# Another order of work on every engine in a patch-token, attention and expert kernel

## What was changed

Only the list ORDER is replaced; no piece's instructions change except that there are 10 `keep` entries (80 dummy matmuls) in place of 23 (134). Read by engine, the parts that differ most are these.

```diff
  TensorE, dummies
- keep: 5 21 6 11 8 5 3 4 2 3 4 4 4 2 2 6 2 8 8 5 5 5 11
+ keep: 7 7 7 4 3 14 14 6 16 2
  TensorE, first norm and linear attention
- bb.0 keep.0.5 tok_turn.1 a_turn.0 keep.1.21 a_qk.0 a_turn.1 keep.2.6 a_turn.2 a_qk.1 a_qk.2 a_kv.0 keep.3.11 a_kv.1 a_turnq.0 a_kv.2 keep.4.8 kv_out.0
+ tok_turn.1 a_turn.0 cen.0 a_qk.0 a_turn.1 bb.0 a_turn.2 keep.1.7 a_qk.1 keep.2.7 a_qk.2 a_kv.0 a_kv.1 a_kv.2 a_turnq.0 kv_out.0
  VectorE, start
- prep_mask.0 prep_id.0 prep_ln1.0 prep_qk.0 wvo_copy.0 a_stats.0 prep_ffn.0 a_norm.0 bb_copy.0 scale.0 scale.1 scale.2 a_stats.1 a_stats.2 a_norm.1 scale.3 a_norm.2 a_r.0 scale.4
+ prep_ln1.0 a_stats.0 prep_qk.0 a_norm.0 a_stats.1 a_stats.2 wvo_copy.0 a_norm.1 scale.0 a_norm.2 a_r.0 a_n2.0 bb_copy.0 a_r.1 scale.1 scale.2 a_r.2 a_n2.1 scale.3
  VectorE, end of attention
- row_split.2 w_x2.0 w_norm.0 w_top.0 w_x2.1
+ row_split.2 scale.4 w_x2.0 scale.5 scale.6 scale.7 w_norm.0 w_x2.1
  ScalarE, attention
- exp.0.1 exp.0.2 y_copy.0 row_put.1 exp.1.0 exp.1.1 exp.1.2 exp.1.3 exp.1.4 exp.1.5 row_put.2 exp.2.0 w_rs.0 y_copy.1 exp.2.1 exp.2.2 w_fT.0 exp.2.3 exp.2.4 exp.2.5 exp.2.6 exp.2.7
+ exp.0.1 high.1 exp.0.2 row_put.1 y_copy.0 exp.1.0 exp.1.1 exp.1.2 exp.1.3 exp.1.4 high.2 exp.1.5 row_put.2 high.3 exp.2.0 exp.2.1 exp.2.2 w_rs.0 high.4 high.5 high.6 exp.2.3 exp.2.4 y_copy.1 exp.2.5 exp.2.6 high.7 exp.2.7
  TensorE, router and experts
- w_out.1 weigh.2.3 weigh.2.4 weigh.2.5 weigh.2.6 weigh.2.7 weigh.2.8 keep.17.8 w_out.2 keep.18.8 w_ft.1 keep.19.5 w_route.1 early.0 early.1 early.2 keep.20.5 w_ft.2 keep.21.5 w_route.2 hidden.0 hidden.1 hidden.2 hidden.3 keep.22.11 hidden.4
+ w_out.1 score.2.8 weigh.2.4 weigh.2.5 weigh.2.6 weigh.2.7 weigh.2.8 w_out.2 w_ft.0 keep.7.6 w_ft.1 w_route.0 keep.8.16 w_route.1 early.0 w_ft.2 early.1 keep.9.2 hidden.0 hidden.1 early.2 hidden.2 hidden.3 w_route.2 hidden.4
```

More of the change, by code:

```diff
@@ L103 @@
 ORDER = """
[L104 to L123, removed]
@@ L124 @@
-    gate.3 gate.4 silu.6 hidden.7 gate.5 silu.7 hidden.8 gate.6 silu.8 combine.0 gate.7 w_best.2 combine.1 combine.2 combine.3 combine.4 gate.8 weight.0
-    combine.5 combine.6 add.0 weight.1 hidden.9 silu.9 combine.7 gate.9 add.1 combine.8 hidden.10 weight.2 silu.10 hidden.11 add.2 silu.11 gate.10
-    combine.9 gate.11 combine.10 weight.3 combine.11 weight2.0
+    prep_ln1.0 keep.0.7 a_stats.0 prep_qk.0 tap.0 tok_copy.0 a_norm.0 tap2.0 tap.1 tok_turn.0 tap2.1 wvo.0 a_stats.1 a_stats.2 wvo_copy.0 a_norm.1 scale.0
@@ new lines @@
+    tok_turn.1 tok_place.0 a_turn.0 cen.0 a_qk.0 a_rstd.0 a_turn.1 tok_copy.1 tok_place.1 bb.0 a_norm.2 a_turn.2 a_xT.0 a_bias.0 keep.1.7 a_rstd.1
+    a_rstd.2 a_qk.1 a_r.0 a_n2.0 keep.2.7 a_square.0 bb_copy.0 a_qk.2 high.0 a_r.1 scale.1 scale.2 a_kv.0 a_r.2 a_kr.0 a_n2.1 a_kr.1 scale.3 prep_mask.0
+    a_fourth.0 a_kv.1 a_kv.2 kv_sum.0 a_kr.2 a_turnq.0 a_xT.1 a_n2.2 a_xT.2 a_square.1 a_square.2 kv_out.0 a_turnq.1 keep.3.4 prep_ffn.0 kv_end.0
+    a_fourth.1 a_bias.1 a_rq.0 b_mix.0 b_mix.1 a_turnq.2 b_turn.0 prep_id.0 keep.4.3 b_mix.2 b_turn.1 a_fourth.2 a_rq.1 kv_rsqrt.0 b_h1.0 b_rq.0 a_end.0
@@ new lines @@
+    b_hl.0 b_projk.0 a_q2.0 a_q2.1 a_rq.2 a_bias.2 a_end.1 a_q2.2 b_h1.1 b_stats.0 b_projq.0 b_hl.1 a_end.2 b_hT.0 b_rr.0 b_turn.2 b_rr.1 low.0 b_tab.0
+    keep.5.14 b_projk.1 b_rq.1 b_stats.1 b_hT.1 b_qs.0 b_rq.2 b_h1.2 b_rr.2 b_projq.1 b_projk.2 b_hqT.0 b_rqc.0 b_turnq.0 b_hl.2 b_tab.1 b_stats.2 b_hT.2
+    b_turnk.0 b_hqT.1 b_ropek.0 b_rqc.1 b_ropeq.0 b_tab.2 b_ropek.1 b_ropeq.1 b_qs.1 keep.6.14 b_putq.0 b_projq.2 b_va.0 b_putk.0 b_turnk.1 b_turnq.1
+    max.0.0 b_hqT.2 b_ropeq.2 max.1.0 b_rqc.2 b_ropek.2 max.2.0 own_d.0 b_va.1 low.1 b_turnk.2 low.2 row_max.0.0 b_qs.2 b_putk.1 max.3.0 b_putq.1
@@ new lines @@
+    row_max.1.0 max.4.0 b_putk.2 row_max.2.0 max.4.1 max.5.0 low.3 b_turnq.2 b_va.2 max.5.1 own_rs.0 b_putq.2 row_split.0 row_max.3.0 row_turn.0
+    row_max.4.0 row_put.0 row_max.4.1 row_max.5.0 row_max.5.1 max.6.0 max.6.1 max.7.0 score.0.0 max.7.1 score.0.1 exp.0.0 max.8.0 exp.0.1 score.0.2
+    weigh.0.0 low.4 r_init.0 row_turn.1 row_split.1 weigh.0.1 low.5 high.1 exp.0.2 row_max.6.0 weigh.0.2 score.1.0 row_put.1 row_max.6.1 score.1.1
+    y_copy.0 score.1.2 row_max.7.0 exp.1.0 max.8.1 row_max.7.1 score.1.3 score.1.4 score.1.5 max.8.2 exp.1.1 row_max.8.0 row_max.8.1 exp.1.2 w_out.0
@@ new lines @@
+    exp.1.3 weigh.1.0 exp.1.4 row_max.8.2 row_split.2 row_turn.2 scale.4 weigh.1.1 high.2 weigh.1.2 low.6 weigh.1.3 score.2.0 score.2.1 exp.1.5 row_put.2
+    low.7 score.2.2 high.3 score.2.3 w_x2.0 scale.5 score.2.4 exp.2.0 scale.6 w_exp.0 score.2.5 exp.2.1 exp.2.2 w_rs.0 score.2.6 score.2.7 weigh.1.4
+    scale.7 weigh.1.5 weigh.2.0 high.4 high.5 weigh.2.1 w_norm.0 weigh.2.2 high.6 weigh.2.3 r_init.1 exp.2.3 w_out.1 score.2.8 exp.2.4 weigh.2.4 w_x2.1
+    y_copy.1 weigh.2.5 weigh.2.6 exp.2.5 weigh.2.7 weigh.2.8 w_out.2 w_ft.0 r_init.2 keep.7.6 exp.2.6 w_norm.1 high.7 w_ft.1 w_route.0 w_x2.2 keep.8.16
@@ new lines @@
+    w_top.0 w_norm.2 w_route.1 exp.2.7 early.0 w_ft.2 exp.2.8 w_rs.1 y_copy.2 early.1 w_fT.0 keep.9.2 w_fT.1 w_rs.2 w_top.1 w_best.0 w_fT.2 silu.0
+    hidden.0 gate.0 hidden.1 early.2 silu.1 hidden.2 hidden.3 gate.1 silu.2 w_route.2 silu.3 gate.2 w_top.2 hidden.4 gate.3 silu.4 w_exp.1 hidden.5
+    w_best.1 silu.5 w_exp.2 hidden.6 combine.0 combine.1 add.0 silu.6 add.1 hidden.7 hidden.8 combine.2 gate.4 gate.5 combine.3 silu.7 gate.6 w_best.2
+    silu.8 combine.4 hidden.9 hidden.10 gate.7 combine.5 combine.6 weight.0 combine.7 silu.9 gate.8 gate.9 combine.8 weight.1 silu.10 hidden.11 gate.10
@@ L127 @@
+    combine.9 weight.2 gate.11 weight.3 silu.11 weight2.0 combine.10 add.2 combine.11
 """
```

## What the kernel has to compute

```python
h = tok(x, W)                         # patches of 16 along T, real FFT, times W: (2, 1024, 64)
h = concatenate([h, txt], axis=1)     # (2, 1152, 64)

n = layernorm(h)                      # first layer norm, then linear attention
q, k, v = split(n @ W_qkv + b_qkv)
q, k = q - mean(q), k - mean(k)
q2, k2 = q*q, k*k
k2 = l2norm(k2 / (sum(k2) + 1e-7), axis=tokens)
q2 = l2norm(q2 / (sum(q2) + 1e-7), axis=channels)
h = h + (v + q2 @ (k2.T @ v) / sqrt(N)) @ W_out + b_out

g = layernorm(h)                      # causal attention, 4 query heads, 2 key heads, rotary
a = rmsnorm(g, ln1_w)
y = softmax(mask(rope(a @ wq.T) @ rope(a @ wk.T).T / 4)) @ (a @ wv.T)
x2 = g + y @ wo.T

f = rmsnorm(x2, ln2_w)                # 8 experts, the best two, hidden width 170
w = top2(softmax(f @ router_w.T))
h = h + x2 + sum_e w[:, e] * ((silu(f @ w1[e].T) * (f @ w3[e].T)) @ w2[e].T)
```

## Baseline

| | |
|---|---|
| median of 3 runs | 112.76 us (112.69 to 114.2) |
| the profiled execution's own time | 112.5 us |
| span of its slowest core | 110.7 us |
| spans of the eight cores | 109.3, 100.0, 110.7, 110.6, 109.2, 110.3, 102.0, 102.2 us |
| busy: TensorE, weight loads, VectorE, ScalarE, GpSimd | 99.2, 77.2, 57.0, 43.3, 33.9 us |
| dummy matmuls | 134 |

### Its profile

One profiled execution on the slowest core, in us unless ns is written; L12 is line 12 of the kernel. 1 busy time (PEld: TensorE's weight loads), 2 busy tenths in 40 slices (PEclk: granted clock), 3 DMA queues, 4 the chain that ended last, 5 costly groups with the idle time before them and its releaser, 6 DMA issues.

```text
span 110.7 us, 1959 instructions; the slowest of 8 cores (100.0 to 110.7 us)
## 1 busy us (share of the span) xinstructions
PE 99.2 (90%) x687; PEld 77.2 (70%) x687; DVE 57.0 (52%) x247; ACT 43.3 (39%) x105; POOL 33.9 (31%) x67
## 2 busy tenths in 40 slices
PE   5866997923999999999999999999999999999990
PEld 2264765813999879999998786473345387999990
DVE  0020027529988011858376993387013864898462
ACT  4000011409577136243521534158495224990130
POOL 7500000203625009650835940001006107500840
PEclk9997599998555555555555555699999999999999
DMA  1999999832000000001000000000000000000001
GB/s 34 241 292 313 282 242 221 170 128 111 0 3 6 0 0 0 0 0 27 0 6 3 3 9 18 0 0 0 3 0 6 0 0 0 6 0 0 0 0 27
DMA packets 2073, 5.95 MB, mean 54 GB/s; under 512 B 1088, under 2 KB 1184, under 8 KB 1680
## 3 DMA queue, kind: packets, MB, share of 16 engines
q1 hardware_dynamic: 2064, 5.84, 20.0%
HBM read 5.61 MB, written 0.07 MB: 51 GB/s over the span
## 4 chain that ended last, share of the span: by engine, by line
PE 70%; DMA 17%; DVE 5%; SPq 4%; issue 1%; ACT 1%; DVEq 0%
DMA WR<-in_w_exp 17%; PE bank L1044 11%; PE bank L844 8%; PE bank L1114 6%; PE bank L1071 6%; PE bank L1009 5%; PE bank L1029 4%; PE bank L969 3%; PE bank L947 3%; PE bank L924 3%; PE bank L926 2%; PE bank L913 2%; PE bank L1050 2%; PE bank L933 2%; PE bank L993 2%; PE bank L956 2%
## 5 line engine op out<-in xcount | busy, mean ns | idle before, releaser
L844 PE MATMUL bank<-zeros 128*128 128x128 bf16 x134 | 15.2, 266 | 0.0
L1044 PE MATMUL bank<-PR,VA 128*33 128x384 f32 (+2 forms) x36 | 12.7, 481 | 0.0
L844 PEld LDWEIGHTS bank<-zeros 128*128 128x128 bf16 x134 | 10.7, 121 | 0.6 <-issue 0.2
L876 PE MATMUL bank<-X,G 128*64 128x256 f32 x64 | 9.0, 446 | 2.0 <-DMA X<-in_x 2.0
L717 DVE TENSOR_REDUCE MXC<-bank 128x1 f32<-128x512 f32 (+3 forms) x15 | 7.7, 550 | 5.1 <-PE bank L1009 4.1
L529 ACT ACTIVATE PR<-bank,bias 128x384 f32<-128x384 f32 (+2 forms) x18 | 8.4, 528 | 2.6 <-PE bank L1029 2.3
L876 PEld LDWEIGHTS bank<-X,G 128*64 128x64 f32 x64 | 6.1, 160 | 4.3 <-issue 2.3
L354 POOL TENSOR_TENSOR WL<-WR,WH 128x341 fp32r<-128x341 f32 x8 | 7.2, 923 | 3.6 <-ACT WH L450 3.6
L550 ACT ACTIVATE SI<-bank,bias 114x288 f32<-114x288 f32 (+1 forms) x12 | 5.7, 503 | 5.6 <-PE bank L1071 5.4
L1071 PE MATMUL bank<-FT,WH 128*114 128x288 f32 (+5 forms) x30 | 7.7, 294 | 0.0
L361 POOL TENSOR_TENSOR H<-H,BB 128x192 f32<-128x192 f32 x3 | 1.9, 618 | 18.7 <-DVE BB L607 16.7
(11 more groups left out here) (176 smaller groups left out, 213.4 us busy)
## 6 DMA issues: line engine op xcount, KB each, us to landing
X<-in_x SPq DMA_DIRECT2D x2, 1088.0 KB, 9.5
WR<-in_w_exp SPq DMA_DIRECT2D x2, 682.2 KB, 16.8
W<-in_w SPq DMA_DIRECT2D x1, 684.0 KB
cst<-in_consts SPq DMA_DIRECT2D x1, 452.0 KB, 12.1
small<-in_w_small SPq DMA_DIRECT2D x1, 403.0 KB, 14.1
Wt<-in_w_tok SPq DMA_DIRECT2D x1, 315.0 KB
HO<-H SPq DMA_DIRECT2D x3, 24.0 KB, 1.9
DO<-D SPq DMA_DIRECT2D x3, 24.0 KB, 1.9
```

Source lines behind the costliest of these rows:

```text
L844: pe.matmul(unread[:, 0:P], zeros[:, 0:P], zeros[:, 0:P], start=True, stop=True)
L876: ins = pe.matmul(dst[C * h:C * h + C, 0:half * NPATCH], G[:, i, :], X[:, b, q, half * h:half * h + half, j:j + NPATCH], start=(i == 0), s ...
L1044: pe.matmul(y[0:YROWS, q0:GW], VA[:, j, :], PR[:, u, q0:GW], start=(j == 0), stop=(j == GT * n + GT - 1)).then_inc(z["pv_done"], 1)
```

## Expected

Bounds: VectorE idle at the front until the expert weights land at 24.3 us, then TensorE, never idle at half clock from about 28 to 72 us. 112.8 - 3.2 - 2.4 - 0.6 + 0.2 = 106.8 us, between 102.0 and 111.5.

## Timing with the edit

The kernel now needs 3.9% less time.

| | before | after |
|---|---|---|
| median of 10 runs | 113.08 us | 108.84 us |
| ratio | | 0.961, 95% interval 0.954 to 0.968 |
| the profiled execution's own time | 112.5 us | 108.38 us |
| spans of the eight cores | 100.0 to 110.7 us | 103.3 to 106.6 us |
| busy on the slowest core: TensorE, VectorE, ScalarE, GpSimd | 99.2, 57.0, 43.3, 33.9 us | 94.2, 55.1, 42.9, 34.1 us |

The kernel is 3.9% faster. A ratio from so few is rough, so the argument rests on the marks read in the traces.

A forecast was written before the change was run, and what follows sets the result against it.

The forecast's parts named there:

- The main cause: Front, VectorE: statistics and norm of group 1 ahead of the first weight scaling start the next transpose about 3.2 us earlier.
- the forecast's second thought: Front, VectorE: the norm of group 2 still stands behind one scaling, ending near 24.7 us, and gains as much.
- The step on fewer dummies: Half-clock stretch, TensorE: 66 dummies before, 42 to 49 after, some 20 fewer at 0.12 us, 2.4 us less.
- The step on the 11 dummies between expert chunks: Last stretch, TensorE: 11 dummies between expert chunks go, 0.6 us less.
- The step on the late weight slices: Attention stretch: late scalings and casts move onto VectorE and ScalarE, which have room; 0.2 us against.
- The rival, the clock: Thinner TensorE may be granted less clock; 8 us of full-clock work at half gives 114.8 us; slower by over 2%: 0.09.

## Looking back

### Why the prediction was right, and where it was wrong

**The main cause was the one forecast.** In the old order VectorE scaled three slices of the expert weights, which land at 24.3 us, before it took the statistics of token groups 1 and 2, whose tokens were ready at 20 to 22 us. In the new order the statistics come first, and the time from the first scaling to the third transpose of the first norm falls from 4.5 to 1.1 us. That transpose starts at 25.65 instead of 28.91 us on the slowest core, the k-v products (keys times values, summed over the tokens) end at 36.5 instead of 39.5 us, and from there to the weighted values TensorE has no idle time to take the gain up. Putting just these three scalings back into the new kernel made its span 109.2 us instead of 105.9 (the old kernel's is 110.3), so this one place is worth 3.3 of the 4.4 us of span. The forecast had 3.2 us.

The size was met by the forecast's second thought. It worked 3.2 us out for the second transpose, which came 4.6 us earlier (22.95 instead of 27.57 us) and bounds nothing; the third, of which it said only that it gains as much, came 3.3 us earlier and sets the time. One scaling still stands ahead of the third group's norm, whose inputs were ready about 2 us before it, and TensorE waits 1.49 us for that norm on the slowest core: an estimate of what moving it too could still bring there, 0.3 to 1.8 us on the others. It was not tried.

**How it gets there was told too simply.** The forecast took the move on VectorE for the whole of it. With VectorE and ScalarE alone reordered at the start, the old kernel's span fell by 1.8 us (108.5 from 110.3). A fall of 3.4 us came only when TensorE's order, GpSimd's order (the keys ahead of a weight slice and bias additions, 0.70 us of TensorE's wait) and the dummies at the start went with it, and the weight slices did not come back elsewhere: with that start the old kernel's span was 106.9 us, and the ratio 0.973 (0.958 to 0.988).

**The step on fewer dummies was mis-sized.** It held that some 20 dummies fewer in the half-clock stretch bring 2.4 us. The price of one was a little high: 0.12 was taken, and taking dummies away brought 0.09 to 0.11 us each. The count was too high: from the third transpose to the first weighted values there are 60 before and 49 after, 11 fewer, and the six more that the forecast counted before fill a wait ahead of that transpose. Thinning the 60 to 49 in the old order brought about 1.1 us up to the first weighted values (0.2 in the k-v products, 0.85 behind them), less than half of what was put down. From the k-v products to the last output projection the new kernel has 14 fewer and gains 1.8 us; the dummies explain some 1.3 us of that, by the 0.09 us each, and the rest was not taken apart.

**The step on the 11 dummies between expert chunks was wrong.** They were put down for 0.6 us. With 10 fewer behind the last output projection, 7 of them between the chunks, the old kernel's time from there to the end stayed at 21.5 us: TensorE's waits there grew from 0.23 to 0.64 us, so a dummy only fills a wait. The new kernel needs 21.9 us. Six sums of its first expert pairs run back to back on GpSimd, and VectorE's last sums wait for them. VectorE's end on the slowest core before, then GpSimd's and VectorE's after:

```profile
107.00 0.66 DVE L806 SCALAR_TENSOR_TENSOR R<-bank,WA,R 96x64 f32<-96x64 f32 x3 [0.28 <-PE bank L1114]
108.02 0.66 DVE L806 SCALAR_TENSOR_TENSOR R<-bank,WA,R 96x64 f32<-96x64 f32 x3 [0.36 <-PE bank L1114]
...
98.94 4.05 POOL L425 TENSOR_TENSOR R<-R,YW 96x192 f32<-96x192 f32 x6 [4.52 <-DVE YW L791]
...
103.10 1.43 DVE L805 SCALAR_TENSOR_TENSOR R<-bank,WA,R 96x64 f32<-96x64 f32 x6 [1.09 <-POOL R L425]
```

In the old kernel the last sums waited 0.36 us for TensorE; in the new one they wait 1.09 us for GpSimd. From TensorE's last product to VectorE's last sum it is 0.70 us before and 1.3 us after, on every core. That GpSimd's sums could set the end was not considered.

**The step on the late weight slices missed the point.** They were charged 0.2 us, and no row shows a cost. What counts is where they do not stand: when the old kernel got the new start and its weight slices were put ahead of the attention, with six weight subtractions in a row on GpSimd beside the first row maxima, a cast of three columns on VectorE took 4.86 us in place of 0.17, TensorE waited 3.31 us, and all of the start's gain was gone (ratio 1.001). With the slices moved behind, during the exponentials, it was 0.973. The Trainium skill, "SBUF — State Buffer", section "SBUF: two separate sides", says that VectorE and GpSimd share a pair of ports as an exclusive lock, which a VectorE operation in a 2-port mode, or with two SBUF inputs against a GpSimd operation that reads SBUF, needs, and which whichever starts first holds for its whole instruction. The traces agree that the cast is held up, and differ in how long: it ended with the last of the six subtractions and not with the first. That the cast runs in such a mode no trace shows.

**The rival, the clock, was real and did not decide.** The fall did come earlier: on the slowest core the grant is 0.56 from 21 to 24 us after, while before it is still 1.00 up to 26 us. But the return came earlier too: full clock came back at about 71 us before and 69 us after on the slowest cores, both times 3 us after the first weighted values. The part that would have hurt lies elsewhere: with no dummies at all the new kernel's clock fell a second time, between 80 and 85 us, on all eight cores, and of 4.8 us gained up to the last output projection 3.1 were lost. The new kernel, with 24 dummies left in that stage, keeps clear of it: its grant is 1.00 from 84 to 92 us.

**The sum.** Forecast -3.2 -2.4 -0.6 +0.2 = -6.0 us; measured by stages -3.0 -1.8 +0.4 = -4.4 us of span, and -4.2 us in the medians. 106.8 us were forecast and 108.84 measured, inside the range of 102.0 to 111.5. The direction and the largest term came by the mechanism that was forecast. The sum was 1.6 us too large, 1.0 of it by the dummies between the expert chunks and what came in their place; and the 1.8 us of the middle stage are nearer to the 2.4 forecast than the dummies alone would have been, with their 1.1 to 1.3 us, which is luck.

### What to carry to other kernels

When an engine stands idle in front of a late transfer, look at what is queued behind that wait and is already ready; moving it ahead pays in full only if the other engines' queues release it as early. Dummies that keep a clock up are worth having only where the tensor engine would wait: taken out of a full stretch each saved about 0.1 us; with all of them gone, those in the waits around the last output projection too, the clock fell and 3.1 us were lost. And work that looks free on an idle engine is not free if a short operation on the chain has to wait for it: 4.86 us in place of 0.17 here.

### What the runs showed of the hardware

- The granted clock is worth more than any order here. One kernel, the new one with three scalings put back, ran in 93.0 us on a core whose clock was full again from 30.6 us, and in 109.4 us on one where it stayed at half until about 72 us; TensorE was without idle time on both from 28 to 36 us, where the grants parted. The first had fallen at 23.7 us, within a wait of 4.9 us for the norm behind the weight scalings, the second at 20.7 us, already ahead of that wait; TensorE had been busy for 2.34 us of the 4 from 16 to 20 us. Why most cores then stayed at half through 40 us of unbroken small matmuls stays open, as it was not tried; the Trainium skill, "TensorE: Matmul & The Clock Gate", Part 1, says that the clock follows how busy the engine was lately. The traces agree in the falls, which came where TensorE had waited; in the return they show TensorE without idle time and half clock side by side for some 40 us.
- The cast of three columns on VectorE, started beside a row of GpSimd operations, lasted until the whole row was done and not one of them: 4.86 us beside six subtractions (5.24 us), 1.40 us beside two (1.77 us), 0.17 us beside none.
- The gap between cores shrank: the spans went from 100.0 to 110.7 us before to 103.3 to 106.6 us after. The slowest core got faster and the fastest of the profiled execution did not: before, two cores had full clock during most of the second norm and the projections and a third up to 43 us; after, none had.
